# A head mixer with its first value product in halves, its norm in two batches, and the scaled maximum on ScalarE

## The edit

Three parts. The first tile's value product is written in two halves, and TensorE waits for each half ahead of the eight matmuls that read it. The norm goes in two batches, the first three tiles of `ORDER` and the fourth: each has its aggregates, epsilon and power, and the normalized rows follow in that order. `top`, the scaled maximum, is made by ScalarE out of V's first row, which in the last two merges stays as it is, and VectorE waits for it where it made it itself. The counts of signals are set to fit.

```diff
@@ -202,14 +202,15 @@
         folds = sum(SCORE_FOLDS.values()) + sum(MIX_FOLDS.values())
         MERGES = ((1, 1), (2, 2), (2, 1), (4, 4), (4, 2), (4, 1), (8, 8), (8, 4), (8, 2), (8, 1))
         sorted_to = {merge: 2 * (n + 1) + (2 if n >= 3 else 0) for n, merge in enumerate(MERGES)}
-        SORT, STEPS = sorted_to[MERGES[-1]], 11 + CH
+        SORT, STEPS = sorted_to[MERGES[-1]], 10 + CH
         ON_VECTOR, SUMS = 1, sum(SCORE_FOLDS[j] < D.bit_length() - 1 for j in ORDER)
         SHARES = ORDER
         halves = [slice(z * R // 2, (z + 1) * R // 2) for z in range(2)]
+        batches = slice(0, CH - 1), slice(CH - 1, CH)
         (masked, xT_made, xT_kept, qkv_made, qkv_kept, pairs_made, S_made, S_kept, z_made, squared, summed, sum_squared,
          delta_made, root_made, clipped, attn_made, o_made, var_made, rstd_made, fold_step, sort_step, dve_step, f_step, x_normed), signals = m.signals(
-            masked=1, xT_made=CH, xT_kept=CH, qkv_made=CH, qkv_kept=CH, pairs_made=2 * CH, S_made=CH, S_kept=SUMS + 3,
-            z_made=1, squared=1, summed=1, sum_squared=1, delta_made=2, root_made=2, clipped=CH - ON_VECTOR, attn_made=CH, o_made=CH, var_made=1, rstd_made=1,
+            masked=1, xT_made=CH, xT_kept=CH, qkv_made=CH, qkv_kept=CH, pairs_made=2 * CH + 1, S_made=CH, S_kept=SUMS + 4,
+            z_made=1, squared=1, summed=1, sum_squared=1, delta_made=2, root_made=2, clipped=CH - ON_VECTOR, attn_made=CH, o_made=CH, var_made=2, rstd_made=2,
             fold_step=folds, sort_step=SORT, dve_step=STEPS, f_step=2 * CH, x_normed=CH)
         block = m.block()
 
@@ -243,8 +244,9 @@
             pool.memset(runs[:, :, 0:1], 0.0).then_inc(runs_made, 1)
             zeroed.clear(pool)
             pool.wait_ge(half_made, 1)
-            pool.wait_ge(*var_made(0, 1))
-            pool.tensor_tensor(rstd[:], veps[:], neg_half[:, 0:TILES], ALU.pow).then_inc(rstd_made.sem, 1)
+            for k, part in enumerate(batches):
+                pool.wait_ge(*var_made(0, k + 1))
+                pool.tensor_tensor(rstd[:, part], veps[:, part], neg_half[:, part], ALU.pow).then_inc(rstd_made.sem, 1)
 
         @block.scalar
         def _(act):
@@ -273,6 +275,7 @@
             pairs = lambda t: t[:].rearrange("p (c l) r -> p c (l r)", l=2)[:, 1::5, :]
             nc.scalar.copy(pairs(U), pairs(V)).then_inc(S_kept.sem, 1)
             nc.scalar.copy(U[:, 0::G - 1, :], V[:, 0::G - 1, :]).then_inc(S_kept.sem, 1)
+            nc.scalar.activation(top[:], V[:, 0, :], ACT.Copy, scale=SCALE).then_inc(S_kept.sem, 1)
             act.wait_ge(*z_made(0, 1))
             nc.scalar.activation(C2[:], Z[:], ACT.Square).then_inc(squared.sem, 1)
             act.wait_ge(*summed(0, 1))
@@ -326,9 +329,12 @@
             pe.wait_ge(*S_kept(0, sum(reduced(j) for j in ORDER)))
             for n, j in enumerate(ORDER):
                 mm(o_ps[j], ident[:], X[:, j, :], start=True, stop=False)
-                pe.wait_ge(*pairs_made(0, CH + n + 1))
                 terms = G >> MIX_FOLDS[j]
                 for g in range(terms):
+                    if n == 0 and g % (G // 2) == 0:
+                        pe.wait_ge(*pairs_made(0, CH + 1 + g // (G // 2)))
+                    elif n > 0 and g == 0:
+                        pe.wait_ge(*pairs_made(0, CH + n + 2))
                     last = mm(o_ps[j], ident[:], prod[(CH + n) % BUFFERS][:, g * E:(g + 1) * E], start=False, stop=(g == terms - 1))
                 last.then_inc(o_made.sem, 1)
 
@@ -402,7 +408,7 @@
 
             flat = lambda t: t[:].rearrange("p a b -> p (a b)")
             sums = V[:].rearrange("p a b -> p (a b)").rearrange("p (r g) -> p r g", g=G)
-            link(ts(top[:], U[:, 0, :], SCALE, None, ALU.mult))
+            dve.wait_ge(*S_kept(0, SUMS + 4))
             fused(Z[:].rearrange("p r g -> p g r"), U[:], SCALE, bc(top[:], 1, G), ALU.mult, ALU.subtract).then_inc(z_made.sem, 1)
             dve.wait_ge(runs_made, 2)
             counts.wait(dve)
@@ -436,23 +442,30 @@
                     dve.wait_ge(*o_made(0, n - BUFFERS + 1))
                 dve.wait_ge(*attn_made(0, n + 1))
                 v = qkv[:, j, 2 * E:3 * E].rearrange("p (g d) -> p g d", d=D)
-                product(CH + n, bc(S[:, :, j * H:(j + 1) * H], 3, D), bc(v, 2, H),
-                        prod[(CH + n) % BUFFERS][:].rearrange("p (g h d) -> p g h d", g=G, h=H), MIX_FOLDS[j])
+                weights, values = bc(S[:, :, j * H:(j + 1) * H], 3, D), bc(v, 2, H)
+                out = prod[(CH + n) % BUFFERS][:].rearrange("p (g h d) -> p g h d", g=G, h=H)
+                if n == 0:
+                    for part in (slice(0, G // 2), slice(G // 2, G)):
+                        tt(out[:, part], weights[:, part], values[:, part], ALU.mult).then_inc(pairs_made.sem, 1)
+                else:
+                    product(CH + n, weights, values, out, MIX_FOLDS[j])
             assert fold.n == folds, fold.n
 
             stat = Chain(dve, f_step, 0)
-            for n, j in enumerate(ORDER):
-                dve.wait_ge(*o_made(0, n + 1))
-                stat.free(nc.vector.bn_stats(stats[:, j, :], o_ps[j]))
-            stat.settle()
-            hold(nc.vector, scrap)
-            for j in ORDER:
-                stat.free(nc.vector.bn_aggr(mv[:, j, :], stats[:, j, :]))
-            stat.settle()
-            ts(veps[:], mv[:, :, 1], LN_EPS, None, ALU.add).then_inc(var_made.sem, 1)
-            dve.wait_ge(*rstd_made(0, 1))
-            for j in range(CH):
-                ts(X[:, j, :], o_ps[j], mv[:, j, 0:1], rstd[:, j:j + 1], ALU.subtract, ALU.mult).then_inc(x_normed.sem, 1)
+            for part in batches:
+                for n, j in list(enumerate(ORDER))[part]:
+                    dve.wait_ge(*o_made(0, n + 1))
+                    stat.free(nc.vector.bn_stats(stats[:, n, :], o_ps[j]))
+                stat.settle()
+                hold(nc.vector, scrap)
+                for n in range(CH)[part]:
+                    stat.free(nc.vector.bn_aggr(mv[:, n, :], stats[:, n, :]))
+                stat.settle()
+                ts(veps[:, part], mv[:, part, 1], LN_EPS, None, ALU.add).then_inc(var_made.sem, 1)
+            for k, part in enumerate(batches):
+                dve.wait_ge(*rstd_made(0, k + 1))
+                for n, j in list(enumerate(ORDER))[part]:
+                    ts(X[:, j, :], o_ps[j], mv[:, n, 0:1], rstd[:, n:n + 1], ALU.subtract, ALU.mult).then_inc(x_normed.sem, 1)
             dve.wait_ge(*x_normed(0, CH))
             assert link.n == STEPS, link.n
```

## The program it belongs to

```python
x = y_de * tril(ones(128, 128), k=-1)             # rows by token, reshaped to 16 heads of 8
q, k, v = (x @ W.T + b for each)
scores = einsum('cthd,ctgd->cthg', q, k) / sqrt(128)   # 16 x 16 per token
attn = entmax15(scores)       # x/2, minus its maximum, sorted; running sums give a threshold tau;
                              # then square(clip(x - tau, 0))
out = einsum('cthg,ctgd->cthd', attn, v)
x = layernorm(y_de + out)
```

## Baseline

| what | us |
|---|---|
| median of 3 runs (lowest, highest) | 745.11 (743.99, 745.36) |
| profiled execution, its own time | 739.97 |
| its span, slowest core | 738.2 |
| spans of the 8 cores | 731.7 to 738.2 |
| VectorE busy, 24 to 36 us (sort) | 11.52 of 12.00 |
| VectorE busy, 36 to 55.8 us (threshold, weights, first product) | 19.20 of 19.80 |
| TensorE busy, 55.8 to 68 us (value sums) | 12.18 of 12.20 |
| VectorE busy, 68 to 80 us (norm, start of the next stage) | 5.11 of 12.00 |

### One profiled run, no edit

One profiled execution on the slowest core, in us unless ns is written; L12 is line 12 of the kernel. 1 busy time (PEld: TensorE's weight loads), 2 busy tenths in 40 slices (PEclk: granted clock), 3 DMA queues, 4 the chain that ended last, 5 costly groups with the idle time before them and its releaser, 6 DMA issues. The chain is left out here.

```text
span 738.2 us, 16813 instructions; the slowest of 8 cores (731.7 to 738.2 us)
## 1 busy us (share of the span) xinstructions
PE 615.6 (83%) x6037; PEld 391.4 (53%) x6072; DVE 591.9 (80%) x1227; ACT 475.2 (64%) x992; POOL 438.1 (59%) x511
## 2 busy tenths in 40 slices
PE   9207579999999999999999999998856678696995
PEld 6207246565656565656565656565623244354563
DVE  3997579998998899989998999888688886852436
ACT  2130569798888888888888888988434665462320
POOL 4000898888888888888787979797113524521000
PEclk9757789999999999999999999999885797998898
DMA  5700201010701070107010601000610000000000
GB/s 147 211 0 0 62 1 52 1 52 2 195 5 52 4 185 19 45 11 189 15 38 20 180 24 31 25 27 12 163 51 1 2 1 1 3 1 1 1 2 14
DMA packets 34404, 34.10 MB, mean 46 GB/s; under 512 B 6545, under 2 KB 26770, under 8 KB 34322
## 3 DMA queue, kind: packets, MB, share of 16 engines
q1 hardware_dynamic: 33600, 32.69, 16.2%
q10 hardware_dynamic: 722, 0.35, 0.3%
HBM read 21.75 MB, written 0.26 MB: 30 GB/s over the span
## 5 line engine op out<-in xcount | busy, mean ns | idle before, releaser
L720 POOL TENSOR_TENSOR stack_t<-stack_qc,stack_sinq 128x256 f32<-128x256 f32 x192 | 146.8, 786 | 49.9 <-ACT stack_qc L749 49.9
L714 POOL TENSOR_TENSOR stack_rn<-stack_ss,all_neg_half 128x8 f32<-128x8 f32 x96 | 161.7, 1684 | 12.6 <-DVE stack_ss L923 12.6
L812 PE MATMUL stack_q_ps<-early_wqk,stack_XT 128*128 128x512 f32 x192 | 104.6, 630 | 2.3 <-DVE stack_qk L942 2.3
L764 ACT COPY early_QT<-stack_tr_ps 64x256 f32<-64x256 f32 x192 | 70.6, 368 | 44.1 <-PE stack_tr_ps L824 39.0
L923 DVE TENSOR_REDUCE stack_ss<-stack_sq 128x8 f32<-128x512 f32 x96 | 65.0, 677 | 9.1 <-ACT stack_sq L745 9.1
L745 ACT ACTIVATE stack_sq<-stack_q_ps 128x512 f32<-128x512 f32 x96 | 58.3, 607 | 19.6 <-PE stack_q_ps L812 19.6
L824 PEld LDWEIGHTS stack_tr_ps<-all_first_ident,stack_qk 128*128 128x128 f32 x384 | 44.7, 143 | 48.0 <-DVE stack_qk L942 29.5
L824 PE MATMUL stack_tr_ps<-all_first_ident,stack_qk 128*128 128x128 f32 x384 | 61.2, 283 | 9.1 <-DVE stack_qk L942 8.9
L837 PE MATMUL stack_s_ps<-early_KT,early_QT 128*64 128x64 f32 x1536 | 55.3, 225 | 10.8 <-ACT early_KT L766 7.3
L725 POOL TENSOR_TENSOR stack_t<-stack_t 128x512 f32<-128x512 f32 x48 | 61.1, 1272 | 1.7
L749 ACT COPY stack_qc<-stack_q_ps 128x512 f32<-128x512 f32 x96 | 57.1, 595 | 2.9 <-PE stack_q_ps L812 1.2
(11 more groups left out here) (331 smaller groups left out, 1464.6 us busy)
## 6 DMA issues: line engine op xcount, KB each, us to landing
stack_V<-stack_V SPq DMA_DIRECT2D x24, 384.0 KB, 3.4
early_wqk<-in_wqkv SPq DMA_DIRECT2D x12, 512.0 KB, 6.3
early_wv<-in_wqkv SPq DMA_DIRECT2D x6, 512.0 KB, 8.0
early_wo<-in_wo SPq DMA_DIRECT2D x6, 512.0 KB, 10.2
early_w<-in_w SPq DMA_DIRECT2D x6, 341.0 KB, 9.2
stack_V<-stack_V SPq DMA_DIRECT2D x24, 64.0 KB, 3.1
early_w<-in_w SPq DMA_DIRECT2D x6, 192.0 KB, 7.1
early_wqk<-in_moe_w_g SPq DMA_DIRECT2D x1, 1024.0 KB, 8.9
```

The costliest lines, as they stand in the source:

```text
L714: pool.tensor_tensor(rn[:, n, :], ss[:, n, :], neg_half[:, 0:8], ALU.pow).then_inc(rn_made.sem, 1)
L720: last = pool.tensor_tensor(o, x, s, ALU.mult)
L764: copy(QT[rows, 2 * g:2 * g + 2, 4 * t:4 * t + 4, h, :], tr_ps[rows, 0:2, :].rearrange("p c (w x) -> p c w x", x=W))
L812: mm(bank(i, step, n)[:], hT(n % 2), wqk[:, p, n // 2].rearrange("p c n -> p (c n)"), start=True, stop=True) \
```

## Measured

Run time stayed within half a per cent, down by 0.41%.

The changed kernel takes 742.29 us (median of 7 runs) against 745.11 us (median of 7); the ratio is 0.9959 with a 95% interval of 0.994 to 0.9977. Taken on 745.1 us this is 3.1 us less, between 1.7 and 4.5. The predicted time was 742.6 us. Two of the seven executions of the changed kernel took 800.09 and 807.22 us, with the four cores of one die at a lower granted clock, as five of 29 later ones of the kernel before did (758 to 794 us); the ratio leaves such executions out.

A forecast was written before the change was run, and what follows sets the result against it. VectorE and TensorE were taken to bound the mixer's last part in turn, with a serial tail behind. 1.1 + 0.2 + 1.2 = 2.5 us takes 745.1 to 742.6 us, between 740.6 and 744.6 in 8 of 10 cases.

The forecast's parts named there:

- TensorE starts its value sums after half a product: Mixer's last part: TensorE waits for half a product, 1.14 us as an estimate, instead of 2.29; 1.1 us gained.
- The scaled maximum leaves VectorE: Mixer, at the sort: ScalarE makes the scaled maximum while VectorE still sorts, taking 0.20 us off VectorE.
- The tail behind the last sum: Mixer's end: three tiles' power runs during the fourth's sum; about 2.35 us stand where 3.54 stood, 1.2 us gained.
- The later stages only shift: Stages behind the mixer: they should only shift; no gain or loss of their own in the sum.
- The rival: TensorE's clock rises no earlier, losing about half the first gain; later clock steps cost some 2 us: 745.6 us; no separate chance.

## Looking back

### Why the prediction was right, and the chain of the tail that it misnamed

The main cause of the measured gain, 3.1 us by the ratio of 0.9959 and 2.8 between the medians: the mixer, whose end every later stage waits for, ends about 2.5 us earlier. The path from its last sorting operation to the next stage's first matmul went from 37.96 to 35.44 us. With two VectorE operations (2.48 us) put in at the mixer's end of the changed kernel, the time was back at 745.01 us, ratio 0.9999 (0.998 to 1.0017). With the first product in halves alone the kernel took 1.0 us less, with the norm in two batches alone 2.0, together about what all three parts gave.

Point by point:

- *TensorE starts its value sums after half a product, 1.1 us.* Right: product to first sum took 1.27 us instead of 2.34, 1.07 gained; the two halves take 2.35 us together, one whole 2.29. Alone it brought the time to 743.56 us, ratio 0.9986 (0.9971 to 1.0001), an interval that just holds no change; in the trace the first sum comes 1.06 us sooner behind the first running sum, on each core. The Trainium skill, "VectorE: DVE Perf Modes", section on the TRN2 errata, has (N + 151) / 0.96 ns for the fp32 addition of two tensors of N elements a partition; for a half of 1024 that makes an estimate of 1.22 us. The trace agrees for this product, 1.216 us for each of the two.
- *The scaled maximum leaves VectorE, 0.2 us.* Right: Z starts 0.65 us after the last sorting operation instead of 0.88; ScalarE starts the maximum at 33.04, 2.5 us ahead of Z. It had no run by itself: a term of 0.03% is seen in a trace and not in a time.
- *The tail behind the last sum, 1.2 us.* The size is right, 1.34 measured (3.51 to 2.17 us; with the norm in two batches alone 742.21 us, ratio 0.9973, 0.9953 to 0.9992), but the chain was not the one named. The prediction ran it through the fourth tile: its statistic, aggregate, epsilon, power, and one normalizing step behind the power. In the trace the power of the first three tiles took 0.86 us and ended at 68.27, and from 68.30 VectorE ran all four normalizing steps in one piece, 1.37 us. The fourth tile's power, 0.56 us instead of the bound of 1.01 taken from the one for four tiles, ended at 68.85, before the step that needs it started (at 69.27). The named chain left out that VectorE still has the three steps of the other tiles to run ahead of the fourth. So by this trace the tail is now bound by the third tile's sum, the power of the first three and VectorE's four steps, and a faster fourth tile by itself would bring nothing; no run tried it. VectorE was free of the fourth tile's statistics only at 68.20, so a faster first power would bring no more than 0.1 us. That the size came near is partly luck: the power was taken too long by 0.45 us and three steps were left out.
- *The later stages only shift.* Right on the average and within the interval: 10.1 us put in at the mixer's end of the kernel before made the program 10.8 us longer (9.2 to 12.4).
- *The rival, a clock of TensorE that rises no earlier and later clock steps that fall worse, 745.6 us.* As a time it did not come. Its terms, half of the first gain and 2 us, add up to 745.2 and not to 745.6, and no row stood behind the 2 us. With the first product in halves alone the rise to 2.4 GHz moved from 60.38 to 59.19 us in the mean of eight cores, as the first sum moved from 55.68 to 54.57. In the changed kernel the rise came 0.6 us sooner and the first sum 1.06, both counted from the first running sum, and TensorE's sums took 0.22 us longer in the mean: a small part of the rival is there, and of the 2.6 us that the three gains make (0.23, 1.06 and 1.34) it leaves 2.4 in the mean of the cores. Whether the change or chance brought it is not shown. In single cores the low clock lasted 2.8 to 6.2 us after the first sum; in the kernel before, the way from there to the next stage's start differed between cores by 1.3 us (16.47 to 17.73).

What the prediction did not see was that the profile that it read belonged to an execution 5 us shorter than the kernel's median. It did no harm, as the sum was made of differences inside the mixer and set on the median.

### What to carry to other kernels

Where the end of a serial stage is what all later ones wait for, tenths of a microsecond can be added up from the rows, and here they reached the end about one for one; a delay of known length in the same place, once to cancel the gain and once four times as long, shows that at small cost. When a wait is split so that a part can go ahead, follow the chain again with the engine that serves both parts: here the end hung on VectorE's four normalizing steps in a row, and not on the last tile's power. And before two spans are compared, compare the granted clock of their long stages on every core: a single profiled execution can be off by more than the whole gain.

### What the runs showed of the hardware

The last stage, in which TensorE is busy for all of 700 to 720 us, has two lengths for the same work, 43.3 to 43.7 us and 49.8 to 50.5, and the granted clock is 1.00 in the one and 0.81 in the other. The changed kernel from 700 to 720 us, its core 1 and then its core 2, which lie on the same die:

```profile
700.00:720.00 20.00, 20.00 (x95) 12.86 (x94) 9.21 (x24) 4.34 (x8) 0.00 (x0) 1.00 0.01 2
```
```profile
700.00:720.00 20.00, 20.00 (x81) 12.73 (x81) 7.93 (x19) 3.58 (x6) 0.00 (x0) 0.81 0.00 1
```

In all six profiled executions cores 0 and 1, 2 and 3, 4 and 5, 6 and 7 had the same length by twos: in the kernel before all four pairs the short one, in the changed kernel only cores 0 and 1, with the first product in halves alone cores 2 to 5, with the norm in batches alone 2 and 3, with two operations (2.48 us) put into the changed kernel 0, 1, 6 and 7, with eight (10.04 us) put into the kernel before 0 and 1. That it goes by these pairs is what six executions show; what decides it in an execution was not tried.

Cores 0 and 1 of the changed kernel did not escape the 0.81: they had it ahead of the last stage. The stretch from 650 to 670 us, core 0 and then core 2:

```profile
650.00:670.00 20.00, 19.61 (x205) 9.92 (x202) 8.83 (x31) 12.10 (x30) 3.81 (x20) 0.81 0.01 2
```
```profile
650.00:670.00 20.00, 16.74 (x204) 9.13 (x199) 6.99 (x25) 10.95 (x27) 2.80 (x14) 1.00 0.00 1
```

Between 685 and 691 us the other six went to 0.81, and from 695 us cores 0 and 1 were at 1.00. So each core of this execution had one of the two costs, and their spans differ by 3.1 us (736.9 to 740.0) where the last stage alone differs by 7.

The Trainium skill, "TensorE: Matmul & The Clock Gate", Part 1, tells of a peak-current limiter that takes the whole die to 13/16 of the clock once three of its cores run dense matmuls. The 0.81 agrees with 13/16. The rest does not agree here: in the execution of before all eight cores were at 1.00 from 700 to 720 us, and in the changed kernel two cores of a die were at 1.00 in that stretch while the other two were at 0.81. The measurement decides.

GpSimd's power took 1.01 us for four numbers a partition, 0.86 for three and 0.56 for one, so a split one costs 1.42 in all instead of 1.01.
